# Mixing stage: the turn of the last tile's normalized rows put behind both halves of the aggregate

## The chip, the cores and the metric

The kernel runs on one core of a Trainium2 chip. The metric is the device time of one execution in microseconds (us), and each timed version is run several times. Five engines are spoken of: PE (TensorE, matmuls and transposes, with its weight loads shown apart as PEld), DVE (VectorE), ACT (ScalarE), POOL (GpSimd) and SP (SyncE, which here only issues DMAs). Each engine works through its own instructions in order, and they meet at counting semaphores.

## The reference

One layer over 1250 nodes of 512 features. Cut to what matters here:

```python
xn = _layernorm(x)
agg = segment_sum((xn @ W.T)[src] * edge_weight[:, None], dst)      # 1250 x 512
agg = where(agg >= 0, agg, alpha * agg)
q, k = elu(q @ R) + 1, elu(k @ R) + 1                               # linear attention, 8 heads
mix = ((q @ (k.T @ v)) / (q @ k.sum() + 1e-6)) @ W_out + b_out
x   = x + agg + mix
xn2 = _layernorm(x)
probs = softmax(xn2 @ gate_w.T + gate_b)                            # 8 experts, top 2, capacity 187
x   = x + routed experts (two products with gelu between) of xn2
```

## The kernel before

The program has four stages. First the tables and weights are prepared. In the second the edges are turned into a dense matrix `A` (nodes by nodes), and the products with the weights that need only `xn` are made. The third, **mixing**, makes `x + agg + mix`, its norm and the gate's logits. Then come the routing, a chain of small DVE operations with small products, and the eight experts, which fill the larger part of the time. Only mixing is touched.

The nodes lie in T = 10 tiles of 125 rows. Mixing goes over them one by one. For tile `t` PE makes the aggregate in two halves (`aggregate(t, 0)` and `aggregate(t, 1)`, L653), each half 15 matmuls of 512 columns into the PSUM bank `PG`. The left operand is the transposed block of `A`, split into a high and a low part (`At`), which ACT (L907) and DVE (L1234) make. ACT then takes the bank out twice, as negative and positive part (`agg_neg` L944, `agg_pos` L945). DVE adds these to `X` (L1279 and L1282) and adds the attention's product (L1285), which PE makes in `attend(t)` (L661, six matmuls). Statistics follow (L1287, L1289).

The normalization of tile `t` is done during tile `t + 1`: ACT takes a square root (L911), DVE a reciprocal (L1239) and the normalized rows `xn2_t` (L1243), PE turns them with four transposes (`turn_xn2`, L631), ACT copies them to `xn2T` (`take_xn2`, L915), PE makes the gate's product (`gate`, L625, eight matmuls in the trace), and DVE adds the bias into `lg` (`logits`, L1248). The names in the trace are `bank` for every PSUM bank and `xn_t` for `xn2_t`.

For the attention's division one tile ahead, PE makes `normalizer(t + 1)` (L637), DVE the reciprocal (`rec_n`, L1252 and L1254), ACT widens it (`n_wide`, L923), and PE turns it (`spread(t + 1)`, L646). `spread` stands between the two halves of the aggregate, so `aggregate(t, 1)` is queued behind it.

The order is written out by hand, engine by engine. There are Fori loops in which the body stands once: on PE tiles 1 to 8, on ACT tiles 1 to 7, on DVE tiles 2 to 8. In a loop a semaphore is compared with a value computed in a register. That shows as ISA or REGISTER_ALU rows in the order of instructions.

Of the kernel before, what the change touches and what calls it, by code (L numbers as in the profile page):

```python
# [44 lines left out]
def ds(start, size):  # L45
    return bass.ds(start, size)


def gps_layer(nc, x, src, dst, edge_weight, gnn_W, gnn_alpha, W_qkv, R_feat, W_out, b_out,
# [52 lines left out]
    with ctx:  # L102
# [76 lines left out]
        first = Region(nc, shared)  # L179
# [4 lines left out]
        first = Region(nc, shared)  # L184
        w_full = first("w_full", [P, G, GC])
        w_rest = first("w_rest", [P, G, GC])
        first = Region(nc, late)
# [297 lines left out]
        def _(pe):  # L485
# [137 lines left out]
            def gate(t):  # L623
                for k in range(KD):
                    last = mm(PL[0:TP, 0:NE], xn2T[:, k, :], gwT[:, k, :], start=(k == 0), stop=(k == KD - 1))  # L625
                last.then_inc(gate_out, 1)

            def turn_xn2(t):
                pe.wait_ge(xn2_ready, t + 1)
                for k in range(KD):  # L630
                    last = tr(PX[:, k * TP:(k + 1) * TP], xn2_t[:, k * P:(k + 1) * P], ident[0:TP, 0:TP])  # L631
                last.then_inc(xn2T_out, 1)

            def normalizer(t):
                pe.wait_ge(qt_c, t + 1)
                for m in range(2):
                    last = mm(PN[0:TP, m * 4:(m + 1) * 4], Qt[:, m, :], k_sums[:, m, :], start=True, stop=True)  # L637
                last.then_inc(n_out, 1)

            def spread(t, first=False):  # L640

                pe.wait_ge(wide_ready, t + 1)
                if not first:
                    pe.wait_ge(qn_ready, t)
                for m in range(2):
                    last = tr(PS[:, m * TP:(m + 1) * TP], n_wide[:, m * P:(m + 1) * P], ident[0:TP, 0:TP])  # L646
                last.then_inc(spread_out, 1)

            def aggregate(t, half):
                pe.wait_ge(at_lo_ready, t * 2 + (half + 1))  # L650
                for b in range(half * T // 2, (half + 1) * T // 2):
                    for n, (a, h) in enumerate(SPLIT):
                        last = mm(PG[0:TP, :], At[:, a, b, :], (H_hi, H_lo)[h][:, b, :], start=(b == 0 and n == 0),  # L653
                                  stop=(b == T - 1 and n == 2))
                last.then_inc(agg_out, 1)

            def attend(t):
                pe.wait_ge(qn_lo_ready, t + 1)
                for m in range(2):
                    for n, (a, w) in enumerate(SPLIT):  # L660
                        last = mm(PM[0:TP, :], Qn_s[:, a, m, :], M_s[:, w, m, :], start=(m == 0 and n == 0),  # L661
                                  stop=(m == 1 and n == 2))
                last.then_inc(mix_out, 1)

            def mix_tile(t, last_one):
                if not last_one:
                    normalizer(t + 1)
                pe.wait_ge(agg_parts, t * 2)
                aggregate(t, 0)
                turn_xn2(t - 1)  # L670
                if not last_one:
                    spread(t + 1)
                aggregate(t, 1)
                pe.wait_ge(xn2T_ready, t)
                gate(t - 1)
                attend(t)


            pe.wait_ge(gt_ready, 2)
# [22 lines left out]
            with pe.Fori(1, T - 1) as t:  # L702
                mix_tile(t, False)
# [125 lines left out]
        def _(act):  # L829
# [75 lines left out]
            def at_hi(t, half):  # L905
                tiles = slice(half * T // 2, (half + 1) * T // 2)
                av(At[:, 0, tiles, :], A[:, tiles, ds(t * TP, TP)], ACT.Copy).then_inc(at_hi_ready, 1)  # L907

            def std2(t):
                act.wait_ge(x2_ready, t + 1)  # L910
                av(sd2[:], stats[:, 1, 1:2], ACT.Sqrt, bias=eps_c[:]).then_inc(std2_done, 1)  # L911

            def take_xn2(t):
                act.wait_ge(xn2T_out, t + 1)
                av(xn2T[:], PX[:, 0:KD * TP].rearrange("p (k t) -> p k t", k=KD), ACT.Copy).then_inc(xn2T_ready, 1)  # L915

            def q_hi(t):
                act.wait_ge(qn_ready, t + 1)
                av(Qn_s[:, 0], Qn[:], ACT.Copy).then_inc(qn_hi_ready, 1)

            def widen(t):
                act.wait_ge(n_step, t * 2 + 2)
                av(n_wide[:].rearrange("p (h d) -> p h d", d=FD), bc(n_rec[:, 1, :].unsqueeze(2), [TP, NH, FD]), ACT.Copy).then_inc(wide_ready, 1)  # L923

            def next_q(t):
                act.wait_ge(qn_ready, t)
                av(Qt[:], QT[:, :, ds(t * TP, TP)], ACT.Copy).then_inc(qt_c, 1)

            def mix_tile(t, first, left):

                if not first:
                    act.wait_ge(mix_out, t)
                    q_hi(t)
                    std2(t - 1)
                if left > 0:
                    widen(t + 1)
                    act.wait_ge(agg_out, t * 2 + 1)
                    at_hi(t + 1, 0)
                if not first:
                    take_xn2(t - 1)  # L940
                if left > 1:
                    next_q(t + 2)
                act.wait_ge(agg_out, t * 2 + 2)
                av(agg_neg[:], PG[0:TP, :], ACT.Relu, scale=-1.0).then_inc(agg_parts, 1)  # L944
                av(agg_pos[:], PG[0:TP, :], ACT.Relu).then_inc(agg_parts, 1)  # L945
                if left > 0:
                    at_hi(t + 1, 1)

# [110 lines left out]
        def _(dve):  # L1059
# [40 lines left out]
            def wait_apart(sem, value):  # L1100

                dve.wait_ge(sem, value)
                dve.sem_inc(waited_apart, 1)
# [133 lines left out]
            def norm2(t, first=False):  # L1237
                dve.wait_ge(std2_done, t + 1)
                v.reciprocal(rstd2[:], sd2[:]).then_inc(rstd2_ready, 1)  # L1239
                dve.wait_ge(rstd2_ready, t + 1)  # L1240
                if not first:
                    dve.wait_ge(xn2_stored, t * 16)
                v.tensor_scalar(xn2_t[:], X[:, ds(t, 1), :].rearrange("p a d -> p (a d)"), stats[:, 1, 0:1], rstd2[:],  # L1243
                                ALU.subtract, ALU.mult).then_inc(xn2_ready, 1)

            def logits(t):
                dve.wait_ge(gate_out, t + 1)
                v.tensor_tensor(lg[:, ds(t, 1), :].rearrange("p a e -> p (a e)"), PL[0:TP, 0:NE], gate_b_all[:], ALU.add).then_inc(lg_ready, 1)  # L1248

            def rec_n(t):  # L1250
                dve.wait_ge(n_out, t + 1)
                v.tensor_scalar(n_rec[:, 0, :], PN[0:TP, 0:NH], 1e-6, None, ALU.add).then_inc(n_step, 1)  # L1252
                dve.wait_ge(n_step, t * 2 + 1)
                v.reciprocal(n_rec[:, 1, :], n_rec[:, 0, :]).then_inc(n_step, 1)  # L1254
# [10 lines left out]
            def mix_tile(t, first, last_one, second_one=False):  # L1265
                xt = X[:, ds(t, 1), :].rearrange("p a d -> p (a d)")
                if not first:
                    norm2(t - 1, second_one)
                if not last_one:
                    rec_n(t + 1)  # L1270
                v.tensor_tensor(xt, xt, bo_all[:], ALU.add).then_inc(x2_step, 1)
                if not last_one:
                    at_lo(t + 1, 0)
                    divide_q(t + 1)
                if not first:
                    logits(t - 1)
                dve.wait_ge(agg_parts, t * 2 + 1)
                dve.wait_ge(x2_step, t * 5 + 1)
                v.scalar_tensor_tensor(out=xt, in0=agg_neg[:], scalar=alpha_neg[:, 0:1], in1=xt, op0=ALU.mult, op1=ALU.add).then_inc(x2_step, 1)  # L1279
                dve.wait_ge(x2_step, t * 5 + 2)  # L1280
                dve.wait_ge(agg_parts, t * 2 + 2)
                v.tensor_tensor(xt, xt, agg_pos[:], ALU.add).then_inc(x2_step, 1)  # L1282
                dve.wait_ge(x2_step, t * 5 + 3)
                dve.wait_ge(mix_out, t + 1)
                v.tensor_tensor(xt, xt, PM[0:TP, :], ALU.add).then_inc(x2_step, 1)  # L1285
                wait_apart(x2_step, t * 5 + 4)
                v.bn_stats(stats[:, 0, :], xt).then_inc(x2_step, 1)  # L1287
                wait_apart(x2_step, t * 5 + 5)
                v.bn_aggr(stats[:, 1, 0:2], stats[:, 0, :]).then_inc(x2_ready, 1)  # L1289
                if not last_one:  # L1290
                    q_lo(t + 1)
                    at_lo(t + 1, 1)
# [235 lines left out]
```

## Time and profile before

| | us |
|---|---|
| median of three runs | 743.73 |
| lowest and highest | 741.56, 743.88 |
| the profiled execution's own time | 742.43 |
| its span in the trace | 740.7 |

| engine | busy us | share of the span |
|---|---|---|
| PE | 642.3 | 87% |
| DVE | 573.6 | 77% |
| ACT | 337.7 | 46% |
| POOL | 245.2 | 33% |

The span is what the profiler saw between the first and the last instruction; 1.7 us of the execution lie outside it. Times in the trace are counted from the span's start. Mixing with its first and its last tile lies between 211 us and 333 us, the routing follows up to about 396 us, and the experts take the rest. A share over the whole span says little about mixing, so the rows below are taken from that stage.

### The profile page before, as it was taken

What the parts mean: (1) busy time and instruction counts of PE and PEld (TensorE: products, weight loads), DVE (VectorE), ACT (ScalarE), POOL (GpSimd) and SP (SyncE); (2) the same over time, 40 slices, a digit from 0 to 9 for tenths busy, and PEclk for the clock granted to TensorE, in tenths of its full rate; (3) what the DMA queues carried; (4) which work ended last, traced back from release to release, by engine and by line L of the source; (5) the groups of instructions that cost most, each with busy time, mean ns of one, the idle gap of its engine ahead of it and who ended that gap; (6) DMA issues with size and microseconds to landing.
All of it is one profiled execution on the core that took longest, in us unless ns stands there. A gap on an engine that the chain in (4) does not pass through costs nothing.

```text
span 740.7 us, 13930 instructions
## 1 busy us (share of the span) xinstructions
PE 642.3 (87%) x4497; PEld 574.3 (78%) x4497; DVE 573.6 (77%) x1121; ACT 337.7 (46%) x718; POOL 245.2 (33%) x195
## 2 busy tenths in 40 slices
PE   2998999999999999971266899999999999999993
PEld 2977777777877777750045899999999999999993
DVE  3599999999946565548873968979797979889761
ACT  2521111111153433323003758778695858686741
POOL 4400000000000000010031474776758594957661
PEclk9699999999999999985556999999999999999997
DMA  8800000000001110125023564776858676776711
GB/s 239 230 1 1 0 0 0 0 0 0 1 1 34 50 52 31 55 86 197 0 72 119 172 199 164 240 240 191 264 183 269 212 220 222 256 232 217 225 21 22
DMA packets 43933, 87.37 MB, mean 118 GB/s; under 512 B 2509, under 2 KB 2672, under 8 KB 43907
## 3 DMA queue, kind: packets, MB, share of 16 engines
q1 hardware_dynamic: 40367, 80.80, 33.5%
q0 software_dynamic: 3072, 6.13, 3.8%
q8 instruction: 14, 0.23, 0.1%
q10 hardware_dynamic: 468, 0.10, 0.1%
q14 instruction: 12, 0.10, 0.0%
HBM read 78.85 MB, written 8.18 MB: 118 GB/s over the span
## 4 chain that ended last, share of the span: by engine, by line
PE 51%; DVE 20%; issue 11%; DMA 7%; ACT 5%; POOL 4%; DVEq 1%; SPq 0%; ACTq 0%; POOLq 0%
PE bank L777 11%; PE bank L543 8%; PE bank L778 8%; PE bank L571 6%; DMA xg<-xn_rows,token 6%; PE bank L653 5%; DVE pre L1453 3%; PE bank L595 2%; PE bank L586 2%; DVE hid L1428 2%; ACT parts L987 2%; DVE parts L1415 2%; POOL parts L462 1%; POOL xg L448 1%; DMA raw_qk<-in_L_mix_W_qkv_dram 1%
## 5 line engine op out<-in xcount | busy, mean ns | idle before, releaser
L987 ACT ACTIVATE parts<-raw 128x512 fp32r<-128x512 f32 x256 | 142.4, 618 | 33.4 <-PE bank L778 30.7
L777 PE MATMUL bank<-xgT,parts 128*128 128x376 f32 x512 | 151.6, 339 | 3.2 <-DVE pre L1453 1.9
L777 PE MATMUL bank<-hid,parts 128*128 128x376 f32 x512 | 152.1, 338 | 1.3 <-DVE pre L1453 1.3
L778 PE MATMUL bank<-xgT,parts 128*128 128x256 f32 x512 | 144.0, 281 | 0.0
L778 PE MATMUL bank<-hid,parts 128*128 128x256 f32 x512 | 143.9, 281 | 0.0
L1415 DVE TENSOR_TENSOR parts<-raw,parts 128x512 fp32r<-128x512 f32 x122 | 115.2, 967 | 13.8 <-ACT parts L987 13.8
L460 POOL TENSOR_TENSOR parts<-raw,parts 128x512 fp32r<-128x512 f32 x61 | 88.7, 1454 | 109.2 <-ACT parts L987 109.0
L777 PEld LDWEIGHTS bank<-xgT,parts 128*128 128x128 f32 x512 | 97.3, 190 | 4.2 <-DVE pre L1453 2.4
L425 POOL MEMSET lower_e<- 125x64 f32 x1 | 0.2, 156 | 302.1 <-DVE stats L1289 302.1
L777 PEld LDWEIGHTS bank<-hid,parts 128*128 128x128 f32 x512 | 96.2, 188 | 3.7 <-DVE pre L1453 3.1
L462 POOL TENSOR_TENSOR parts<-raw,parts 128x512 fp32r<-128x512 f32 x61 | 98.9, 1621 | 0.0
L778 PEld LDWEIGHTS bank<-xgT,parts 128*128 128x128 f32 x512 | 98.8, 193 | 0.0
L778 PEld LDWEIGHTS bank<-hid,parts 128*128 128x128 f32 x512 | 96.6, 189 | 0.0
L543 PEld LDWEIGHTS bank<-key1h,src_w 128*128 128x128 bf16 x972 | 65.2, 102 | 23.0 <-DVE src_w L1119 11.7
L543 PE MATMUL bank<-key1h,src_w 128*128 128x130 bf16 x972 | 72.1, 230 | 8.3 <-DVE A L1136 8.3
L1119 DVE TENSOR_TENSOR src_w<-src1h,col_w 128x1536 bf16<-128x1536 bf16 x81 | 77.3, 955 | 0.0
L1453 DVE TENSOR_REDUCE pre<-bank 128x188 f32<-128x376 f32 x128 | 69.3, 542 | 7.4 <-PE bank L778 6.9
L1428 DVE TENSOR_TENSOR hid<-gel,hid 128x376 fp32r<-128x376 f32 x64 | 71.8, 1122 | 0.1
L653 PE MATMUL bank<-H_hi,At 125*125 125x512 f32 x200 | 67.6, 403 | 0.3 <-ACT agg_pos L945 0.3
L1025 ACT ACTIVATE gel<-pre,b1T 128x188 f32<-128x188 f32 x128 | 54.2, 445 | 20.5 <-DVE pre L1453 19.6
L571 PE MATMUL bank<-Wcat,xnT 128*125 128x256 f32 (+1 forms) x160 | 58.1, 496 | 0.0
L653 PEld LDWEIGHTS bank<-H_hi,At 125*125 125x125 f32 x200 | 37.1, 186 | 9.0 <-issue 0.4
(246 smaller groups left out, 922.1 us busy)
## 6 DMA issues: line engine op xcount, KB each, us to landing
raw<-in_L_ffn_w_dram SPq DMA_DIRECT2D x64, 1024.0 KB, 5.2
out_dram<-X SPq DMA_DIRECT2D x10, 250.0 KB
xn_rows<-xn_t SPq DMA_DIRECT2D x10, 250.0 KB
X<-in_x_dram SPq DMA_DIRECT2D x1, 2240.0 KB
raw_qk<-in_L_mix_W_qkv_dram SPq DMA_DIRECT2D x1, 2048.0 KB, 8.8
raw_g<-in_L_gnn_W_dram SPq DMA_DIRECT2D x1, 1024.0 KB, 18.1
Wv<-in_L_mix_W_qkv_dram SPq DMA_DIRECT2D x1, 1024.0 KB, 21.4
Wo<-in_L_mix_W_out_dram SPq DMA_DIRECT2D x1, 1024.0 KB, 21.3
```

The source lines that it names most:

```text
L460: g.tensor_tensor(parts[:, c, 1, CH - 2, :], raw[:, c, CH - 2, :], parts[:, c, 0, CH - 2, :].bitcast(F32), ALU.subtract)
L462: g.tensor_tensor(parts[:, c, 1, CH - 1, :], raw[:, c, CH - 1, :], parts[:, c, 0, CH - 1, :].bitcast(F32), ALU.subtract).then_inc(w_end_re ...
L543: last = mm(to(j), src_w[:, slot, j, part, :], key1h[:, slot, j, :].rearrange("p (b w) -> p b w", w=SW), start=(j == 0 and part == 0), sto ...
L571: last = mm(ps, xnT[:, k, :], Wcat[:, k, cols], start=(k == 0), stop=(k == KD - 1))
L653: last = mm(PG[0:TP, :], At[:, a, b, :], (H_hi, H_lo)[h][:, b, :], start=(b == 0 and n == 0), stop=(b == T - 1 and n == 2))
L777: mm(ps[:, 0:2 * SLOTS], parts[:, slot, 0, row, cols], moving, start=start, stop=False, skip_group_check=True)
L778: return mm(ps[:, 0:WIDE], parts[:, slot, 1, row, cols], moving[:, 0:WIDE], start=False, stop=stop, skip_group_check=True)
L987: av(parts[:, c % WR, 0, j, :], raw[:, c % WR, j, :], ACT.Copy).then_inc(w_hi_ready, 1)
L1119: return v.tensor_tensor(src_w[:, slot].rearrange("p c w (r j) -> p c w r j", j=2), bc(src1h[:, slot].rearrange("p c (r j) -> p c r j", j= ...
L1415: low = v.tensor_tensor(parts[:, c % WR, 1, j, :], raw[:, c % WR, j, :], parts[:, c % WR, 0, j, :].bitcast(F32), ALU.subtract)
L1428: v.tensor_tensor(hid[:, q:q + 2, SLOTS:], gel[:, q % 4:q % 4 + 2, :], hid[:, q:q + 2, 0:SLOTS].bitcast(F32), ALU.subtract).then_inc(hid_l ...
L1453: v.tensor_reduce(pre[:, q % 4, :], PH[q % 3][:, 0:2 * SLOTS].rearrange("p (a s) -> p s a", a=2), AX_X, ALU.add).then_inc(pre_ready, 1)
```

## The change

In PE's loop body and in its copy for the last tile the transposes `turn_xn2(t - 1)` go from between the two halves of the aggregate to behind both. `attend(t)` follows, and `gate(t - 1)` with its wait for `xn2T` comes last; before it was `gate`, then `attend`. ACT takes `xn2T` behind the two parts of the aggregate, no longer ahead of them. DVE's `logits(t - 1)` goes from ahead of the additions to `X` to behind them and ahead of the statistics. The work of each engine is the same in kind and number.

```diff
@@ PE
                 aggregate(t, 0)
-                turn_xn2(t - 1)
                 if not last_one:
                     spread(t + 1)
                 aggregate(t, 1)
+                turn_xn2(t - 1)
+                attend(t)
                 pe.wait_ge(xn2T_ready, t)
                 gate(t - 1)
-                attend(t)
@@ ACT
-                if not first:
-                    take_xn2(t - 1)
                 if left > 1:
                     next_q(t + 2)
                 act.wait_ge(agg_out, t * 2 + 2)
                 av(agg_neg[:], PG[0:TP, :], ACT.Relu, scale=-1.0).then_inc(agg_parts, 1)
                 av(agg_pos[:], PG[0:TP, :], ACT.Relu).then_inc(agg_parts, 1)
+                if not first:
+                    take_xn2(t - 1)
@@ DVE
-                if not first:
-                    logits(t - 1)
                 dve.wait_ge(agg_parts, t * 2 + 1)
                 dve.wait_ge(x2_step, t * 5 + 1)
 ...
                 v.tensor_tensor(xt, xt, PM[0:TP, :], ALU.add).then_inc(x2_step, 1)
+                if not first:
+                    logits(t - 1)
                 wait_apart(x2_step, t * 5 + 4)
                 v.bn_stats(stats[:, 0, :], xt).then_inc(x2_step, 1)
```

DVE in its loop body, before (-) and after (+); `lg` is the logits, the three `X` rows are the additions:

```order
 L1258 TENSOR_TENSOR Qn<-Qt,bank 128x250
+L1275 ISA
+L1276 ISA
+L1277 SCALAR_TENSOR_TENSOR X<-agg_neg,alpha_neg,X 125x512
+L1278 REGISTER_ALU
+L1279 REGISTER_ALU
+L1280 TENSOR_TENSOR X<-X,agg_pos 125x512
+L1281 REGISTER_ALU
+L1283 TENSOR_TENSOR X<-X,bank 125x512
 L1248 ISA
 L1248 TENSOR_TENSOR lg<-bank,gate_b_all 125x8
-L1277 ISA
-L1278 ISA
-L1279 SCALAR_TENSOR_TENSOR X<-agg_neg,alpha_neg,X 125x512
```

`lg` with its register wait stood ahead of the first addition and stands behind the third now. The lines of the additions have moved up by two.

PE at the end of its loop body, after the change; `PE` turns `xn_t` (L631), attends (L661) and makes the gate's product (L625):

```order
 L653 MATMUL bank<-H_hi,At 125x512
+L631 MATMUL bank<-ident,xn_t 128x125 x4
+L661 MATMUL bank<-M_s,Qn_s 125x512 x6
 L625 MATMUL bank<-gwT,xn2T 125x8 x4
-L661 MATMUL bank<-M_s,Qn_s 125x512 x6
 L702 REGISTER_ALU
```

The transposes came here from between the halves, and the attention's six matmuls went ahead of the gate's.

ACT in its loop body:

```order
 L907 ACTIVATE At<-A 125x625
-L915 ACTIVATE xn2T<-bank 128x500
 L926 REGISTER_ALU
 L927 ISA
 L927 ACTIVATE Qt<-QT 128x250
-L943 REGISTER_ALU
-L944 ACTIVATE agg_neg<-bank 125x512
-L945 ACTIVATE agg_pos<-bank 125x512
+L941 REGISTER_ALU
+L942 ACTIVATE agg_neg<-bank 125x512
+L943 ACTIVATE agg_pos<-bank 125x512
+L915 ACTIVATE xn2T<-bank 128x500
```

The copy to `xn2T` moved behind both parts of the aggregate.

## Rows read from the trace of the kernel before

**Rows 1.** Busy time by stretch: start and end, length, PE, PEld, DVE, ACT, POOL, clock, DMA

```profile
272.00:284.00 12.00, 11.45 (x59) 9.03 (x58) 7.36 (x16) 4.34 (x9) 0.00 (x0) 1.00 0.13 43
```

**Rows 2.** Waits between 225 and 325 us: total us, times, longest

```profile
DVE lg L1248 <- PE bank L625: 29.2, 9, 4.4
...
PE bank L631 <- DVE xn_t L1243: 3.5, 8, 0.8
```

**Rows 3.** Timeline of a looped tile: start, us, engine, line, operation [idle before]

```profile
268.08 0.94 PE L625 MATMUL bank<-gwT,xn2T 128*125 128x8 f32 x8
268.28 0.60 ACT L944 ACTIVATE agg_neg<-bank 125x512 f32<-125x512 f32 x1 [1.67 <-PE bank L653]
268.77 0.59 ACT L945 ACTIVATE agg_pos<-bank 125x512 f32<-125x512 f32 x1
...
268.87 1.65 PE L661 MATMUL bank<-M_s,Qn_s 128*125 128x512 f32 x6
269.16 0.17 DVE L1248 TENSOR_TENSOR lg<-bank,gate_b_all 125x8 f32 x1 [3.10 <-PE bank L625]
...
269.39 0.75 DVE L1279 SCALAR_TENSOR_TENSOR X<-agg_neg,alpha_neg,X 125x512 f32 x1
...
270.72 0.47 PE L653 MATMUL bank<-H_hi,At 125*125 125x512 f32 x1
...
274.80 0.41 PEld L631 LDWEIGHTS bank<-ident,xn_t 125*128 125x128 f32 x4 [0.80 <-DVE xn_t L1243]
274.80 0.65 PE L631 MATMUL bank<-ident,xn_t 125*128 125x125 f32 x4 [0.36 <-DVE xn_t L1243]
...
276.03 0.57 ACT L915 ACTIVATE xn2T<-bank 128x500 f32<-128x500 f32 x1
```

**Rows 4.** Chain that ended last, next tile: start, us, engine and line

```profile
281.60 0.70 DVE X L1282
282.33 0.70 DVE X L1285
...
283.16 0.70 DVE stats L1287
...
286.97 0.43 PE bank L646 x2
287.40 3.52 PE bank L653 x15
```

**Rows 5.** Timeline of tile 0, which has no logits ahead of its additions

```profile
223.98 0.58 ACT L944 ACTIVATE agg_neg<-bank 125x512 f32<-125x512 f32 x1
...
224.59 0.75 DVE L1279 SCALAR_TENSOR_TENSOR X<-agg_neg,alpha_neg,X 125x512 f32<-125x512 f32 x1 [0.97 <-ACT agg_neg L944]
```

**Rows 6.** Timeline of tiles 8 and 9 and of what follows them

```profile
313.62 0.60 ACT L944 ACTIVATE agg_neg<-bank 125x512 f32<-125x512 f32 x1 [3.01 <-PE bank L653]
...
318.96 0.39 PE L653 MATMUL bank<-H_hi,At 125*125 125x512 f32 x1
...
319.93 0.65 PE L631 MATMUL bank<-ident,xn_t 125*128 125x125 f32 x4 [0.57 <-DVE xn_t L1243]
320.33 0.47 PE L653 MATMUL bank<-H_hi,At 125*125 125x512 f32 x1
...
324.08 0.60 ACT L944 ACTIVATE agg_neg<-bank 125x512 f32<-125x512 f32 x1 [2.89 <-PE bank L653]
...
324.94 0.75 DVE L1279 SCALAR_TENSOR_TENSOR X<-agg_neg,alpha_neg,X 125x512 f32<-125x512 f32 x1
...
329.48 1.09 PE L631 MATMUL bank<-ident,xn_t 125*128 125x125 f32 x4 [3.16 <-DVE xn_t L1243]
331.26 1.85 PE L625 MATMUL bank<-gwT,xn2T 128*125 128x8 f32 x8 [0.68 <-ACT xn2T L915]
```

**Rows 7.** All transposes of L631: least, median, longest ns, first and last start

```profile
L631 PE MATMUL bank<-ident,xn_t x40: 270/270/470, 229.7 to 330.2; 125*128 125x125 f32 x40
```

**Rows 8.** Busy time by stretch, columns as in rows 1, behind tile 9

```profile
328.40:328.60 0.20, 0.00 (x0) 0.00 (x0) 0.00 (x0) 0.20 (x1) 0.14 (x1) 0.91 0.00 0
328.60:328.80 0.20, 0.00 (x0) 0.00 (x0) 0.12 (x1) 0.05 (x1) 0.20 (x1) 0.50 0.00 0
```

## The prediction

> **What bounds the kernel now.** I read the page first to find the stage. I then took the stretches of mixing, its waits, one tile of its timeline, and the chain that ended last.
>
> In a stretch of mixing PE is busy 11.45 of 12 us and DVE 7.36 [rows 1], which looks like a stage bound by PE. The chain says otherwise. Call A(t) the moment at which ACT starts `agg_neg` of tile t, 0.20 us after PE issues the next instruction behind the aggregate [rows 3]. A is 268.28 in tile 4 and 313.62 in tile 8 [rows 3, 6]: 45.34 us over four periods, 11.33 us each, so A(5) is 279.61. The chain of one period runs: `agg_neg` and `agg_pos` on ACT, three additions on DVE, the statistics, DVE's further work up to the reciprocal, `n_wide`, `spread` on PE (286.97, which is A(5) + 7.36), the second half of the aggregate (3.52 us) and the next A [rows 4]. 7.36 and 3.97 us up to the next A are the period, so it is a cycle of dependencies: what is saved on its DVE part comes back in every tile.
>
> PE is close behind. It waits 0.36 us for `xn_t` ahead of the transposes [rows 2, 3] and 0.19 us for `n_wide` behind them (274.80 + 0.65 against A + 7.36). DVE meanwhile waits for the gate's product 29.2 us over nine tiles [rows 2]. Most of that costs nothing, since the aggregate isn't ready either. Its end does: `agg_neg` ended at 268.88, but the first addition, queued behind the logits, began at 269.39, A + 1.11 [rows 3].
>
> **The change part by part.** No instruction is added or taken away, and no DMA is moved. The writes of `X` and of `xn2_t` on SP wait for DVE's `x2_ready` and `xn2_ready`, neither of which comes from a moved instruction, so POOL and SP only shift with their tiles.
>
> *The first addition, in the loop.* Without the logits ahead it follows `agg_neg`, which ends at A + 0.60. In tile 0, where there are no logits and no register waits, it began 0.03 us after that end [rows 5]. In the loop two register waits stand ahead of it, and there it came 0.23 us after the start of the operation ahead of it [rows 3]. So it starts between A + 0.63 and A + 0.83. I take the later, because it is the same instruction behind the same two waits. The gain is 1.11 - 0.83 = 0.28 us, at most 0.48. `agg_pos` ends at A + 1.08 and the second addition comes 0.88 us behind the first (281.60 in the next tile against 269.39 + 11.33), at A + 1.71, so that part isn't waited for.
>
> *The third addition* would start at A + 1.71 + 0.73 = A + 2.44, 0.73 being the distance in rows 4. It waits for `attend`. The transposes now stand ahead of `attend` in place of the gate. From the gate's first matmul to attend's is 0.79 us (268.08 to 268.87). Four transposes take 0.41 us of weight loads and 0.40 us up to the next matmul [rows 3, 6]. Attend ends at A - 0.20 + 0.41 + 1.65 = A + 1.86. It is 0.6 us early: no cost, and this cover is used up only if four transposes take more than 1.0 us.
>
> The rows have 270 ns for one transpose [rows 7], but the four overlap, 0.65 us in all [rows 3], and so they did in the place they have now left. On this the Trainium skill, page TensorE: Matmul & The Clock Gate, Part 4: PE-mode transpose, speaks against the change: about 275 ns for one in a kernel's context. As a length of one the trace agrees. As a cost of each, an estimate from the skill's page is 4 x 275 = 1.10 us, by which attend would end at A + 2.55 and the gain of the tile be gone.
>
> *The gate and the logits.* The transposes end at A + 0.45. ACT takes the aggregate's parts 0.49 us apart, so `xn2T` starts at A + 0.98, or at A + 1.1 if it waits for `agg_pos` to end, and lasts 0.57 us: done at A + 1.55 to 1.67. Attend starts at A + 0.21, and PE is through with issuing its six matmuls 1.4 us later (six of the 15 that take 3.52 us in rows 4), at A + 1.65. So the gate hardly waits, starts by A + 1.7, runs 0.94 us and ends at A + 2.65; the logits can start at A + 2.8. The third addition ends at A + 3.13, so they are hidden by 0.3 us. Behind the addition the statistics wait 0.14 us for its result (282.33 + 0.69 to 283.16), and the logits of 0.17 us lie in this gap. They cost from 0 to the 0.23 us by which they held the operation behind them before. I take 0.17 - 0.14 = 0.03. What is queued behind a late gate is everything on DVE: statistics, `At` low part, `n_wide`.
>
> On ACT the high part of `At` for the next tile is now behind `xn2T`: it ends half a microsecond later, at about A + 2.3. Its reader on DVE comes behind the statistics, after A + 4. Nothing.
>
> *PE's first half.* Its queue up to `spread` grows by no work: -0.20 + 0.41 + 0.79 + 1.85 (attend and normalizer, 268.87 to 270.72) + 3.52 = A + 6.4. `n_wide` lets `spread` go at A + 7.36 - 0.25 = A + 7.11. The two waits of before become one of 0.7 us. PE's load isn't the bound, but the period can't fall below some 6.4 + 3.97 = 10.4 us.
>
> Net per looped tile: 0.28 - 0.03 = 0.25 us. It is passed on to A(t + 1) for t = 2 to 7: 6 x 0.25 = 1.50 us.
>
> *Tile 1 and the end of tile 9* are outside DVE's loop. There the addition came at A + 0.86 (324.08 to 324.94, rows 6) and can come at A + 0.63 [rows 5]: 0.23 - 0.03 = 0.20 us each, 0.40 together.
>
> *From tile 8 to tile 9* there is no `spread`. What held the second half was the transposes' wait for `xn_t`: PE began its last matmul of the first half at 318.96, the transposes at 319.93, the second half at 320.33, A(9) at 324.08. Now the stretch is that up to 318.96, plus 0.23 us to the next slot, plus the transposes now ahead (0.40), plus the same 3.75 us: 323.34. Gain 0.74 us. The `At` low part of this half comes 1 us before its start and isn't late.
>
> Sum: 1.50 + 0.40 + 0.74 = 2.64 us. After A(9) the chain of statistics, square root, `xn_t`, transposes, gate and logits leads into the routing, one chain of DVE and small products; the weights' loads start from the same event. I see nothing there that takes a shift up, so 2.6 us go through to the end. The profiled execution took 742.43 us (span 740.7 and 1.7 around it): 739.8. The median of the runs is 1.3 us higher. I go half way and say **740.5 us**.
>
> With the low values of every bound (0.05 us in a looped tile, 0 in tiles 1 and 9, 0.6 us for tile 9's half) the gain is 0.9 us; with the high ones (0.48, 0.23, 0.8) it is 4.1 us.
>
> **The rivals.**
>
> *The logits cost behind what they cost ahead.* For it: a short operation with its register wait held its follower 0.23 us [rows 3]. Against: the gap of 0.14 us is there to be filled. The looped gain is 0.05 us: 0.3 + 0.74 + 0.1 = 1.1 us, 742.0 us by the same middle. Chance 0.22.
>
> *The clock stays up behind tile 9.* PE ran out of work at 326.33 (324.68 + 1.65). The granted clock fell at about 328.56 from 1.00 to 0.50, that is from 2.4 to 1.2 GHz [rows 8], and transposes and gate took 1.09 and 1.85 us [rows 6] where they take 0.65 and 0.94 at full clock [rows 3]. With the gate last PE works until A(9) + 2.65 instead of + 2.25, and the transposes come at A(9) + 5.2 instead of + 5.4. The idle stretch falls from 3.16 to 2.55 us. If the clock falls as long after the end of work as before (2.23 us), it falls at + 4.88 and is down again when they start. It is a matter of 0.3 us. If it holds, 0.44 + 0.91 = 1.35 us more: 739.1 us. Chance 0.13.
>
> *The transposes don't overlap.* Behind the aggregate they take 4 x 0.27 = 1.08 us [rows 7], 0.67 more than I count. Then attend is issued by A + 2.3, the gate ends at A + 3.25, and the logits start at A + 3.4, and the statistics are no earlier than before. Tile 9 keeps 0.07 us: no gain, 743.0 us. It is what the skill's figure would give. Against it: the rows of the same four instructions. Chance 0.04.
>
> *The gate comes late and stands in front of the statistics.* This is the one that ends slower. Transposes, `xn2T` and gate are now one chain across PE, ACT and PE that must fit beside the additions, as it did not need to before. From a start of the gate at A + 2.0 the logits hold the statistics (2.0 + 0.94 + 0.14 is about A + 3.13), and from A + 2.3 the tile is slower than before. For it are the rows at the end, where transposes and gate take 1.09 and 1.85 us [rows 6]. With these attend is issued by A + 2.3, the gate ends at A + 4.2, the logits follow at A + 4.35 and the statistics at A + 4.45, 0.9 us later than before in each of eight tiles: 7 us, 750 us. With half of the excess the statistics come at A + 3.75, 0.2 us late: 1.6 us less the 0.5 left in tile 9, 744.2 us, which I take for it. Against it: those rows are at half clock, and in mixing the clock is 1.00 [rows 1]. Chance 0.06.
>
> **How the numbers follow.** My forecast has 0.55, the rivals 0.22, 0.13, 0.04 and 0.06. What a measurement can tell from no change is 0.3%, 2.2 us: below 741.5 is faster, above 746.0 slower. Of my case three in four lie beyond it, of the clock's nearly all, of the logits' one in ten, which gives 0.56 faster. Slower is half of the last rival and what the spread of the runs (741.56 to 743.88) can make of the others, 0.06, and the same gets 0.38. All times above start from 743.1 us, half way between the profiled execution and the median. The range is 738.2 to 742.9: downward 743.1 less the high gain of 4.1 us, and 0.8 more for the clock; upward 743.1 less the low gain of 0.9 us, and 0.7 for the median's place. My own case is 739.3 to 741.6.
>
> **What would show it.** In the changed profile:
> - A(t) is 11.08 us apart in the loop;
> - the first addition starts at A + 0.83 and has ACT's `agg_neg` as its releaser;
> - the logits start right behind the third addition and no row has DVE waiting for the gate;
> - the statistics start at A + 3.3 where it was A + 3.55;
> - PE waits once a tile, some 0.7 us, for `n_wide`;
> - A(9) - A(8) is 9.72 us instead of 10.46.
>
> It is wrong if DVE waits for L625 ahead of `lg`, if the third addition waits for attend (L661), if the transposes behind the aggregate take over 0.65 us, or if the gain in mixing is seen and the routing or the experts become longer by as much.

## The result and the profile after

Six runs of the changed kernel have a median of 738.34 us (737.07 to 739.41). Six of the kernel before, the three shown among them, have 741.78 us. The ratio is 0.9948, with a 95% interval of 0.9935 to 0.9961. As a time that ratio is 3.9 us (2.9 to 4.8), where the medians differ by 3.4. The profiled execution took 739.41 us, its span is 737.7 us.

The time said was 740.5 us and lies 2.2 us above the median, inside the range of 738.2 to 742.9. Two things in it were wrong. The gain was worked out as 2.64 us, a ratio of 0.9964, which is less than the interval holds. And the level from which it was taken, 743.1 us, lies 1.3 us above what six runs of the kernel before have as their median. Measured against that median the forecast says only 1.3 us of gain, about a third of what came. That the time lies in the range is luck in part: the low end, 0.1 us below the median, has in it 0.8 us for a clock that stays up behind tile 9, which didn't happen.

The looped tile after the change stands against [rows 3]. Columns are start, length, engine, line and operation:

```profile
278.39 0.58 PEld L631 LDWEIGHTS bank<-ident,xn_t 125*128 125x128 f32 x4
278.63 0.59 PE L631 MATMUL bank<-ident,xn_t 125*128 125x125 f32 x4
...
278.97 1.64 PE L661 MATMUL bank<-M_s,Qn_s 128*125 128x512 f32 x6
279.32 0.59 ACT L943 ACTIVATE agg_pos<-bank 125x512 f32<-125x512 f32 x1
279.56 0.75 DVE L1277 SCALAR_TENSOR_TENSOR X<-agg_neg,alpha_neg,X 125x512 f32 x1 [2.87 <-ACT agg_neg L942]
279.79 0.60 ACT L915 ACTIVATE xn2T<-bank 128x500 f32<-128x500 f32 x1
...
280.45 1.03 PE L625 MATMUL bank<-gwT,xn2T 128*125 128x8 f32 x8
...
281.16 0.69 DVE L1283 TENSOR_TENSOR X<-X,bank 125x512 f32 x1
...
281.77 0.16 DVE L1248 TENSOR_TENSOR lg<-bank,gate_b_all 125x8 f32 x1
282.00 0.69 DVE L1287 BATCH_NORM_STATS2 stats<-X 125x6 f32 x1
...
285.80 0.43 PE L646 MATMUL bank<-ident,n_wide 125*128 125x125 f32 x2 [0.31 <-ACT n_wide L923]
```

A(5), the start of `agg_neg`, is 278.82 here. The transposes, attend and the gate stand in the new order. The first addition starts at A + 0.73 (A + 1.11 before), attend ends at A + 1.79 against a third addition at A + 2.34, the logits begin under the end of the third addition, and the statistics follow at A + 3.18 (A + 3.55). `spread` is released at A + 6.98 (A + 7.36). So everything from the first addition on is 0.37 to 0.38 us earlier.

The releaser has changed too. These are the waits between 225 and 325 us:

```profile
DVE X L1277 <- ACT agg_neg L942: 27.8, 10, 3.9
...
PE bank L646 <- ACT n_wide L923: 3.4, 7, 1.6
...
PEld bank L625 <- ACT xn2T L915: 2.4, 9, 0.3
```

The row of DVE waiting for the gate, 29.2 us in [rows 2], is gone, and so is the one of PE waiting for `xn_t`. In their place stand the aggregate itself, and the 0.26 us that the gate's weight loads wait for `xn2T` in each tile.

The distances of A from tile to tile put the gain in its places. The span starts differently from execution to execution: A(0) is 223.98 before and 224.66 after, from work that nothing here touched, so only distances are compared.

| stretch | before | after | gain | said |
|---|---|---|---|---|
| A(0) to A(1) | 10.61 | 10.53 | 0.08 | 0 |
| A(1) to A(2) | 11.01 | 10.76 | 0.25 | 0.20 |
| A(2) to A(8), six periods | 68.02 | 65.74 | 2.28 | 1.50 |
| A(8) to A(9) | 10.46 | 9.79 | 0.67 | 0.74 |
| A(9) to the last logits | 9.06 | 8.83 | 0.23 | 0.20 |
| sum | | | 3.51 | 2.64 |

Behind mixing nothing takes it back: from the last logits to the first matmul of the experts are 66.05 us before and 65.95 after. From there to the end of the span they are 341.5 and 341.4. The span is only 3.0 us shorter since the work ahead of mixing took 0.7 us more in this execution.

### The profile page after: what moved, and what is told of

It reads as the page before. It is cut to its first block, busy times and chain, and to the rows that moved or that the text cites. A ratio compares the mean times of both kernels' runs of the same rounds, so it can differ in the third digit from the quotient of the medians.

```text
span 737.7 us, 13930 instructions
## 1 busy us (share of the span) xinstructions
PE 636.9 (86%) x4497; PEld 569.5 (77%) x4497; DVE 572.9 (78%) x1121; ACT 336.7 (46%) x718; POOL 245.2 (33%) x195
## 4 chain that ended last, share of the span: by engine, by line
PE 53%; DVE 18%; issue 10%; DMA 6%; ACT 4%; POOL 3%; DVEq 1%; ACTq 0%; POOLq 0%
PE bank L777 11%; PE bank L543 9%; PE bank L571 7%; PE bank L778 7%; PE bank L653 6%; DMA xg<-xn_rows,token 6%; DVE pre L1453 3%; PE bank L595 2%; PE bank L586 2%; DVE hid L1428 2%; DVE parts L1415 2%; ACT parts L987 2%; POOL parts L462 1%; POOL xg L448 1%; PE bank L763 1%
## 5 line engine op out<-in xcount | busy, mean ns | idle before, releaser
L1415 DVE TENSOR_TENSOR parts<-raw,parts 128x512 fp32r<-128x512 f32 x122 | 115.1, 966 | 13.8 <-ACT parts L987 13.8
```

Source lines behind the costliest of these rows:

```text
L1415: low = v.tensor_tensor(parts[:, c % WR, 1, j, :], raw[:, c % WR, j, :], parts[:, c % WR, 0, j, :].bitcast(F32), ALU.subtract)
```

## The experiments

Each was timed beside the kernel before on one chip, and each ratio is to it. Periods are those of A in the loop, from each kernel's own profile.

**The logits alone.** The kernel before with DVE's part of the change and nothing else:

```diff
-                if not first:
-                    logits(t - 1)
                 dve.wait_ge(agg_parts, t * 2 + 1)
 ...
                 v.tensor_tensor(xt, xt, PM[0:TP, :], ALU.add).then_inc(x2_step, 1)
+                if not first:
+                    logits(t - 1)
```

> The kernel before with DVE's logits alone moved behind the additions; PE and ACT keep their old order. Theory: the cycle is closed by the first addition waiting behind the logits, so this part alone brings the looped gain. The gate (done at A + 0.75) is no wait, attend ends at A + 2.24 and the third addition comes at A + 2.33. Period in the loop 10.96 us as in the changed kernel (11.33 before), the step from A(8) to A(9) shorter by 0.38 instead of 0.67; 3.2 us in all, ratio to before 0.9957. Rival: the gain comes from the transposes leaving the place between the halves; then the period stays at 11.3 and the ratio at 1.000.

Measured: 738.97 us, ratio 0.9955 (0.9938 to 0.9971). Its timeline in the loop, with PE's gate and transposes in their old places:

```profile
278.23 0.94 PE L625 MATMUL bank<-gwT,xn2T 128*125 128x8 f32 x8
...
279.02 1.65 PE L661 MATMUL bank<-M_s,Qn_s 128*125 128x512 f32 x6
279.16 0.75 DVE L1277 SCALAR_TENSOR_TENSOR X<-agg_neg,alpha_neg,X 125x512 f32 x1 [2.95 <-ACT agg_neg L944]
...
280.79 0.69 DVE L1283 TENSOR_TENSOR X<-X,bank 125x512 f32 x1
281.39 0.16 DVE L1248 TENSOR_TENSOR lg<-bank,gate_b_all 125x8 f32 x1
281.62 0.69 DVE L1287 BATCH_NORM_STATS2 stats<-X 125x6 f32 x1
```

A(5) is 278.43, so the first addition starts at A + 0.73 here as well. The period is 10.98 us, from A(8) to A(9) are 10.14 us (0.32 less than before). The trace holds nearly the whole looped gain and half of tile 9's. From A(0) to the last logits it gains 2.7 of the 3.5 us. What PE's and ACT's new order adds by itself is the other 0.8: 0.35 us at tile 9, 0.22 from A(1) to A(2) (10.98 here), 0.03 in each of the six periods and 0.10 from A(0) to A(1) (10.63 here). The runs can't tell 0.9955 from 0.9948. The rival, by which the transposes' place makes the gain, falls.

**The logits left ahead.** The changed kernel with DVE's old order, under PE's and ACT's new one:

```diff
+                if not first:
+                    logits(t - 1)
                 dve.wait_ge(agg_parts, t * 2 + 1)
 ...
-                if not first:
-                    logits(t - 1)
                 wait_apart(x2_step, t * 5 + 4)
```

> The changed kernel with DVE's logits back ahead of the additions; PE and ACT keep the new order. Theory: the gate now ends at A + 2.65, the logits start at A + 2.8 and hold the first addition until A + 3.0, 1.9 us later than before in each of nine tiles; period some 13.2 us, 16 us slower than before in all, ratio 1.022. Rival: the transposes' move is what gains and DVE has slack; ratio 0.996 to 1.000.

Measured: 764.02 us, ratio 1.0297 (1.0279 to 1.0314). Of the six periods from A(2) to A(8) four are 13.25 us, and the first addition starts at A + 3.03, as said. The other two are 14.5 us. That was not foreseen, and the ratio said was 1.022. Timeline of PE and two stretches (length, PE, PEld, DVE, ACT, POOL, clock) of the first of these:

```profile
267.01 0.40 PE L653 MATMUL bank<-H_hi,At 125*125 125x512 f32 x1
270.01 0.68 PE L646 MATMUL bank<-ident,n_wide 125*128 125x125 f32 x2 [2.60 <-ACT n_wide L923]
270.34 0.77 PE L653 MATMUL bank<-H_hi,At 125*125 125x512 f32 x1
```
```profile
268.00:269.00 1.00, 0.00 (x0) 0.00 (x0) 0.75 (x3) 0.00 (x0) 0.00 (x0) 1.00 0.34 88
...
270.00:271.00 1.00, 0.99 (x4) 0.90 (x5) 0.40 (x2) 0.50 (x1) 0.00 (x0) 0.50 0.33 127
```

PE idles 2.6 us for `n_wide`, and in this tile the granted clock falls from 1.00 to 0.50, that is from 2.4 to 1.2 GHz, in the course of the idle time. The second half of the aggregate starts at half speed, and the tile takes 1.3 us more. PE idles the same 2.6 us ahead of `spread` in all six periods, and the clock fell in two of them. So the late gate costs 1.9 us a tile directly, and more through the clock. The order on PE and that on DVE belong together; either DVE order works with the old PE order, only one with the new.

**The gate ahead of attend.** The changed kernel with PE's two products exchanged:

```diff
                 turn_xn2(t - 1)
-                attend(t)
                 pe.wait_ge(xn2T_ready, t)
                 gate(t - 1)
+                attend(t)
```

> The changed kernel with PE's gate back ahead of attend, behind the transposes. Theory: the gate waits for xn2T until A + 1.6, attend starts at A + 2.4 and ends at A + 4.05; the third addition comes at A + 4.1 instead of A + 2.33, 1.75 us a tile, nine tiles; 15.7 us slower than the changed kernel, some 12 slower than before, ratio 1.016. Rival: PE has 0.3 us of idle time and the order behind the aggregate is hidden; ratio 0.995.

Measured: 762.42 us, ratio 1.0276 (1.0255 to 1.0297). Timeline of a tile with A at 287.18:

```profile
288.80 1.04 PE L625 MATMUL bank<-gwT,xn2T 128*125 128x8 f32 x8 [1.23 <-ACT xn2T L915]
...
289.69 1.63 PE L661 MATMUL bank<-M_s,Qn_s 128*125 128x512 f32 x6
...
291.44 0.69 DVE L1283 TENSOR_TENSOR X<-X,bank 125x512 f32 x1 [1.96 <-PE bank L661]
```

PE waits 1.23 us for `xn2T`, attend starts at A + 2.5 and the third addition at A + 4.26, 1.9 us late. The period is 12.9 us where the clock is 1.00 (275 to 300 us). Elsewhere periods run up to 13.8 us, and the mean clock is 0.92 from 225 to 270 us and 0.87 from 300 to 340. That is a part of why the ratio lies above the 1.016 said. So "gate product last" is what keeps the new place of the transposes from costing more than it gives.

**The logits behind the statistics.** The changed kernel with `logits(t - 1)` behind `at_lo(t + 1, 1)`:

```diff
-                if not first:
-                    logits(t - 1)
                 wait_apart(x2_step, t * 5 + 4)
 ...
                     at_lo(t + 1, 1)
+                if not first:
+                    logits(t - 1)
```

> The changed kernel with DVE's logits later still, behind the statistics and the low part of At. Theory: the logits fill a gap of 0.14 us between the third addition and its statistics and cost nothing there; the statistics start 0.84 us behind the third addition in both, and here 0.1 to 0.2 us is added on the way to n_wide, 0 to 1.3 us slower than the changed kernel, ratio to before 0.995 to 0.997. Rival: in the gap they cost 0.03 to 0.1 us a tile, so that it is faster by up to 0.7 us.

Measured: 740.7 us, ratio 0.9974 (0.9962 to 0.9985). The statistics start at A + 3.17, where the changed kernel has them, so the logits cost nothing in the gap. Behind `At`'s low part they cost 0.07 us a tile (period 11.03): half a microsecond in the trace up to A(9). The runs say more: the ratio lies above what was expected and above the changed kernel's interval, by 1.9 us. What makes the other 1.4 us isn't shown. The rival, by which it would be faster, falls.

**The changed kernel again.** The same code, on the chip on which the waits and the reciprocal, below, were timed.

> The changed kernel itself once more, so that the other kernels of this group have it on their chip. Both theories: ratio to before 0.9948.

Measured: 738.54 us over ten runs, ratio 0.9967 (0.9947 to 0.9987). Its distances up to A(9) are those of the first trace: 10.97 us a period, 9.79 us for tile 9. From A(9) to the last logits it needs 9.71 us and not 8.83, since one instruction, the last tile's normalized rows, took 1.43 us instead of 0.55. The rows of the first profile and then of this one, with what POOL does beside it:

```profile
326.05 0.55 DVE L1243 TENSOR_SCALAR xn_t<-X,stats,rstd 125x512 f32<-125x512 f32 x1
326.26 1.23 POOL L431 MEMSET xg<- 96x1024 f32 x1
```
```profile
326.51 1.43 DVE L1243 TENSOR_SCALAR xn_t<-X,stats,rstd 125x512 f32<-125x512 f32 x1
326.72 0.94 POOL L431 MEMSET xg<- 96x1024 f32 x1
```

In all twelve profiles, the kernel before among them, POOL's filling of `xg` starts 0.20 to 0.21 us behind DVE's instruction. In seven the two take 0.55 and 1.23 us, in five 1.43 and 0.94, and the same kernel shows both. So one of the two gives way to the other; over what isn't shown. The 0.23 us of gain in the table's last stretch can drown in it. The span all the same is 734.5 us, 3.2 less. The two chains of waits, the changed kernel's first and this one second, show where:

```profile
381.64 11.70 DMA xg<-xn_rows,token
```
```profile
382.98 7.81 DMA xg<-xn_rows,token
```

The gather of the first expert's rows landed 3.9 us sooner after its issue. It lands 7.8 to 8.4 us or 11.7 to 12.0 us after it, in any of the kernels here (11.8 in the profiled execution before), and nothing changed in it. The larger part of the difference is in POOL's own instruction, the changed kernel's first again:

```profile
381.64 6.72 POOL L448 DMA_INDIRECT xg<-xn_rows,token  x1 [0.30 <-issue]
```
```profile
382.98 4.23 POOL L448 DMA_INDIRECT xg<-xn_rows,token  x1 [0.30 <-issue]
```

It takes 4.23 us in the two profiles with the early landing and 6.7 in the ten others. What makes it longer isn't shown. The spread is wider than the gain in question and must be kept out of it by comparing stretches of the trace. The experts vary too: in the two profiles of the kernel with the reciprocal ahead, below, they take 340.0 and 342.4 us.

**The waits exchanged.** The term of the gain that was missed most was the start of the first addition: A + 0.73 instead of A + 0.83. The changed kernel with two waits in the other order:

```diff
-                dve.wait_ge(agg_parts, t * 2 + 1)
                 dve.wait_ge(x2_step, t * 5 + 1)
+                dve.wait_ge(agg_parts, t * 2 + 1)
```

> The changed kernel with the two waits ahead of the first addition in the other order, x2_step (long met) first and agg_parts last. Theory: the value of a wait that blocks is computed ahead of the block and costs nothing, only the register value of the wait behind it is paid; with nothing behind it the first addition starts 0.03 to 0.05 us behind agg_neg instead of 0.13, 0.08 to 0.1 us a tile, 0.6 us in all, period 10.87. Rival: the 0.13 us are the price of a semaphore in a loop, whatever the order; period 10.96.

Measured: 737.77 us, ratio 0.9944 (0.9913 to 0.9975). The period is 10.86 us, the first addition starts at A + 0.63 in the loop. The chain of waits in the changed kernel, and then in this one:

```profile
278.82 0.61 ACT agg_neg L942
279.43 0.03 issue
279.46 0.05 DVEq L1276
279.51 0.05 issue
279.56 0.77 DVE X L1277
```
```profile
278.04 0.61 ACT agg_neg L942
278.65 0.03 issue
278.67 0.76 DVE X L1277
```

So of the two register waits only the one behind the blocking wait costs, 0.1 us (DVEq is DVE's sequencer). This fits the theory that the blocking wait's value is computed ahead of the block; the trace shows the time and not the computing. With the long-met wait first, nothing is left behind the block. In tiles 0, 1 and 9, which aren't in DVE's loop, the exchange costs 0.08 us (the addition at A + 0.70 to 0.72 instead of 0.61 to 0.63), which was not foreseen; why is open. It is a gain of 0.45 us from A(0) to A(9), too little for the runs to tell.

**The reciprocal ahead of the norm.** In the changed kernel the cycle still runs through `n_wide`, and DVE makes the last tile's norm ahead of the reciprocal from which `n_wide` comes:

```diff
-                if not first:
-                    norm2(t - 1, second_one)
                 if not last_one:
                     rec_n(t + 1)
+                if not first:
+                    norm2(t - 1, second_one)
```

> The changed kernel with DVE's reciprocal of the normalizer ahead of the last tile's norm instead of behind it. Theory: the loop is still held by the cycle through n_wide, and the norm (0.9 us with its waits) lies in it for no reason once the transposes are out of the way. Spread is released at A + 6.1 instead of A + 6.98, but PE has its first half done only at A + 6.5: the period falls from 10.96 to 10.5 us and PE becomes the bound. 0.9 us in tile 1, 0.3 in tile 2, 0.47 in each of six: 4.0 us faster than the changed kernel, ratio to before 0.9895. Rival: the transposes or the At low part take over as the last wait, no gain.

Measured: 731.89 us, ratio 0.989 (0.9844 to 0.9936), and once more in further rounds.

> The same kernel as e5_reciprocal_ahead, timed in more rounds because its interval was wide. Theory: its trace is 6 us shorter than before's in mixing (4.0 of the cycle, and the 3.5 of the change, less what other stages vary), ratio to before 0.990. Rival: a part of the 0.989 was luck in the gather's landing, which differs between executions by 2 to 3 us, and the ratio is 0.993.

Measured: 735.93 us against 742.94 before, ratio 0.9896 (0.9879 to 0.9913). The period is 10.45 us in both profiles, and `spread` starts at A + 6.52. The chain of the first of them, over a whole period, has only PE in it:

```profile
258.56 3.60 PE bank L653 x15
262.16 0.21 PE bank L646 x2
262.38 3.50 PE bank L653 x15
265.88 0.43 PE bank L631 x4
266.30 1.39 PE bank L661 x6
267.69 0.88 PE bank L625 x8
268.57 0.43 PE bank L637 x4
```

These seven groups are 10.44 us, the period. From A(0) to A(9) are 92.76 us, 4.06 less than in the changed kernel (96.82), where 4.0 was said. This version beats both kernels.

**The same edit on the kernel before.**

> The kernel before with the same one edit, the reciprocal of the normalizer ahead of the norm. Theory: here the transposes stand between the halves ahead of spread, and they wait for the norm, which now comes 0.36 us later; they start at A + 6.9 and spread at A + 7.3 instead of 7.36. Nearly nothing: 0 to 0.5 us, ratio 0.9995. It would show what the transposes' move opens. Rival: the transposes' place is of no weight, and the gain is the same 4 us as on the changed kernel.

Measured: 739.11 us over ten runs, ratio 0.9982 (0.9954 to 1.001). Its timeline between the two halves:

```profile
284.88 0.41 ACT L923 ACTIVATE n_wide<-n_rec 125x256 f32<-125x256 f32 x1 [1.04 <-DVE n_rec L1254]
...
285.73 0.65 PE L631 MATMUL bank<-ident,xn_t 125*128 125x125 f32 x4 [0.64 <-DVE xn_t L1243]
...
286.21 0.38 PE L646 MATMUL bank<-ident,n_wide 125*128 125x125 f32 x2
```

`n_wide` is ready at 285.29 and is used at 286.21, as the transposes stand ahead of it and wait for `xn_t`. The period is 11.18 us (11.33 before), and from A(0) to A(9) the gain is 1.3 us, more than the 0.5 said. The rival's 4 us don't come. So the reciprocal's edit is worth 2.8 us more on the changed kernel than on the one before. That this comes from the transposes' move is read from the rows above, where they hold `spread`: the two kernels differ in the place of the logits too, and none with the logits behind, the transposes between the halves and the reciprocal ahead was run.

**The normalizer ahead of the gate.** On top of the reciprocal's edit PE makes `normalizer(t + 2)` between attend and the gate, to fill the wait for `xn2T`:

```diff
-                if not last_one:
-                    normalizer(t + 1)
                 pe.wait_ge(agg_parts, t * 2)
 ...
                 attend(t)
+                if left > 1:
+                    normalizer(t + 2)
                 pe.wait_ge(xn2T_ready, t)
```

> The kernel of e5_reciprocal_ahead with PE's normalizer of the tile after next between attend and the gate, to fill the wait for xn2T. Theory: PE is the bound there, but the gate's first matmul comes only 0.06 us behind attend's last slot, so what shows as 0.26 us of idle weight loads is nearly all hidden: 0 to 0.06 us a tile, 0 to 0.5 us in all, period 10.40 to 10.45. Rival: the whole 0.26 us is lost in every tile and comes back, period 10.2, 2 us faster than e5_reciprocal_ahead.

Measured: 735.2 us, ratio 0.9897 (0.9882 to 0.9912), no difference from the kernel without it (0.9896) in the runs. The period is 10.34 us, 0.10 less. That is more than the 0.06 of the theory and far from the rival's 0.26: most of this wait of weight loads behind running matmuls was hidden. It also moves the gate on by itself. A tile with A at 265.84:

```profile
267.82 1.02 PE L625 MATMUL bank<-gwT,xn2T 128*125 128x8 f32 x8
...
268.99 0.17 DVE L1250 TENSOR_TENSOR lg<-bank,gate_b_all 125x8 f32 x1
...
269.21 0.69 DVE L1289 BATCH_NORM_STATS2 stats<-X 125x6 f32 x1
```

The gate starts at A + 1.98, 0.35 us later than in the changed kernel, and the statistics at A + 3.37, 0.2 us later. Here PE is the bound, so it costs nothing.

## Why the prediction was right or wrong

Two steps failed. In the sum of the gain the term of the first addition was too small, and the level from which the gain was taken was too high. What bounds the stage and why the change gains was right.

*What bounds.* Right. A cycle of 11.33 us whose DVE part is led by the logits' wait: taking the logits away alone gives the looped gain but for 0.03 us, and the cycle's parts (7.36 and 3.97) became 6.98 and 3.98.

*The first addition.* This is the first step that failed, as a term too small. Its place was bounded between A + 0.63 and A + 0.83 and the later was taken, on the ground that two register waits had cost 0.23 us behind the logits. It starts at A + 0.73. Those 0.23 us were not two waits alone. In tile 1, outside the loop and without register waits, the addition followed the logits' start by 0.09 us (A + 0.78 and A + 0.87 before the change). The exchange of the two waits shows that just one wait, 0.1 us, is paid behind the block. So 0.28 us a tile was 0.38. That is 0.6 of the 0.87 us missing in the sum.

*The logits' price.* Said 0.03 us in a range from 0 to 0.23; it is 0: the statistics start 0.83 to 0.84 us behind the third addition, as without them. They begin 0.08 us before the addition's end in the trace (281.77 against 281.85). That is 0.2 us over eight tiles. The rival by which they cost the same behind as ahead is out.

*Attend and the transposes.* Right: the transposes at A - 0.19, attend at A + 0.15 and ended at A + 1.79 (said 1.86), the third addition unhindered. The four transposes take 0.59 us with their overlap. The Trainium skill, page TensorE: Matmul & The Clock Gate, Part 4: PE-mode transpose, has about 275 ns for one in a kernel's context. As the length of one the trace agrees (a median of 269 ns after the change); as a cost of each, an estimate of 4 x 275 = 1.10 us, it would have been wrong here.

*The gate.* Nearly right. It starts at A + 1.63 and ends at A + 2.66 (said 1.7 and 2.65). The slack was half of the 0.3 us said: in the last experiment a gate 0.35 us later puts the statistics 0.2 us later. That is the mechanism of the rival with the late gate. With the logits ahead of the additions, in the second experiment, it costs 1.9 us a tile. What the rival took as its cause, transposes and gate at half speed, didn't come in mixing.

*PE's wait.* Said 0.7 us for `n_wide` in each tile, and the row has 0.31. Counted as the prediction counted, from the slot behind the last matmul of the first half, it is 0.47: the slot comes at A + 6.5 where 6.4 was said, and `spread` goes at A + 6.98 where 7.11 was said. PE had less room than thought, which shows when the reciprocal goes ahead and the period stops at 10.45 us.

*Tile 9.* Said 0.74 us, measured 0.67. Tile 1's end was right too (0.25 for 0.20). The 0.08 us from A(0) to A(1) weren't in the sum. With the logits moved alone they don't come (10.63), so they belong to PE's or ACT's order; how isn't shown.

*The clock behind tile 9.* Right that it would be down. It fell at 325.7, 1.6 us after PE's end at 324.14 and not the 2.2 us counted before, so the argument by a fixed distance was unsound, though its outcome held: the transposes took 1.09 us again.

*The level.* This is the other step that failed, and the larger. Half way between the profiled execution (742.43) and the median of three (743.73) was a poor middle. The three runs were 743.88, 743.73 and 741.56, and three more came at 741.33 to 741.87. The gather's landing, some 4 us apart between executions, is enough to explain such a spread. That it does so in those runs isn't shown, since none of the six has a profile. The choice of level and not a mechanism cost 1.3 of the 2.2 us by which the time was missed; the rest is the gain's size.

## What to carry to other kernels

Where engines meet in a cycle, look for the instruction that is queued ahead of the cycle's next step and waits for something the step doesn't need. Here a DVE operation of 0.17 us held nine tiles by 0.24 to 0.38 us each, and moving it alone was three quarters of the gain in the trace. Ask of an edit that gains little what it lets the next one do: PE's and ACT's new order was worth 0.8 us, and with it a two-line exchange brought 4 us where it had brought 1.3, and the stage to PE's own bound. A forecast of a third of a per cent has to be told as a difference, and the level taken from more runs than three.

## What the runs showed of the hardware

- In DVE's loop, a semaphore wait whose value comes from a register cost nothing extra where it was the one that blocked, and 0.1 us where it stood behind it (first addition 0.13 us behind `agg_neg`'s end, 0.03 with the waits exchanged).
- Where PE's weight loads waited 0.26 us behind running matmuls, other work put into the wait gave back 0.10 us (period 10.45 to 10.34).
- The logits, 0.17 us long, cost nothing between the third addition and the statistics (start to start 0.84 us with them, 0.83 without).
- Idle stretches of PE of 2.6 us, one in each tile with a late gate, brought the granted clock from 1.00 to 0.50 in some tiles and not in others (two of six periods at 14.5 us, four at 13.25): a late releaser can cost more than its lateness.
- The gather from HBM by token landed at either about 8 or about 12 us after its issue, with the same code; POOL's instruction for it took 4.23 or 6.7 us.
- Where an instruction of DVE (125x512) and one of POOL (a memset of 96x1024) started 0.2 us apart, they took 0.55 and 1.23 us in seven profiles and 1.43 and 0.94 us in five, with the same code.
